# Third spectral layer: modes kept with the column mode outermost, from the convolution stage to the inverse stage

## The edit

`pass_conv` collects the four quarters of a sample in one tile, with the column mode b outside the row mode a, and stores them in one DMA. The mixing table is permuted on the host to match. In `mix_modes` the two halves of the 64 values of a slot are kept apart in Yb, so that a store writes one run of 4 KB for each sample and half. In the inverse, a partition of UT, which is one column mode, reads one run of 4 KB in each load, where it read 32 runs of 128 bytes. The first spectral layer (groups = 1) keeps its layout. The order of the row modes in F3 and G3 changes for G3 alone. In full but for the semaphore names and the waits on them:

```diff
@@ -718,13 +718,17 @@
         Rb = z.sb("R", [P, 2, SC, 64])
         Xb = z.sb("X", [P, 2, B, SC])
         XB = z.sb("XB", [P, 2, SC, 2, 16])
-        Yb = z.sb("Y", [P, 2, SLOTS, 64])
+        Yb = z.sb("Y", [P, 2, groups, SLOTS, 64 // groups])
         corr = z.sb("corr", [C, n, B])
         PS = z.ps("PS", [P, 8, 512])
         in_ = (z.sem("in0"), z.sem("in1"))
         out_ = (z.sem("out0"), z.sem("out1"))
         ready, mixed, low, high, step, blank = (z.sem(s) for s in ("ready", "mixed", "low", "high", "step", "blank"))
         block = z.enter_context(nc.Block())
+
+        def of_slots(par, upper):
+            banks = PS[:, 4 * par + 2 * upper:4 * par + 2 * upper + 2, :]
+            return banks.rearrange("p w (s k v) -> p k (w s) v", k=groups, v=64 // groups)
 
         @block.sync
         def _(sp):
@@ -778,8 +782,7 @@
 
                 after(dve, out_[par], i * 128)
                 dve.wait_ge(mixed, i * 4 + (2 * par + 2))
-                dve.tensor_copy(Yb[:, par, SLOTS // 2:].rearrange("p s v -> p (s v)"),
-                                PS[:, 4 * par + 2:4 * par + 4, :].rearrange("p k v -> p (k v)")).then_inc(high, 1)
+                dve.tensor_copy(Yb[:, par, :, SLOTS // 2:, :], of_slots(par, 1)).then_inc(high, 1)
 
             def turn(i, more):
                 for par in range(2):
@@ -820,15 +823,18 @@
                 for par in range(2):
                     after(act, out_[par], i * 128)
                     act.wait_ge(mixed, i * 4 + (2 * par + 1))
-                    act.activation(Yb[:, par, 0:SLOTS // 2].rearrange("p s v -> p (s v)"),
-                                   PS[:, 4 * par:4 * par + 2, :].rearrange("p k v -> p (k v)"), ACT.Copy)\
-                       .then_inc(low, 1)
+                    act.activation(Yb[:, par, :, 0:SLOTS // 2, :], of_slots(par, 0), ACT.Copy).then_inc(low, 1)
                     act.wait_ge(low, i * 2 + (par + 1))
                     act.wait_ge(high, i * 2 + (par + 1))
                     for j in range(4):
                         for h in range(2):
-                            act.dma_start(out[:, h, bass.ds((i * 2 + par) * SC + SLOTS * j, SLOTS), :],
-                                          Yb[32 * j + 16 * h:32 * j + 16 * h + B, par]).then_inc(out_[par], 16)
+                            mine = Yb[32 * j + 16 * h:32 * j + 16 * h + B, par]
+                            if groups == 1:
+                                act.dma_start(out[:, h, bass.ds((i * 2 + par) * SC + SLOTS * j, SLOTS), :], mine[:, 0])\
+                                   .then_inc(out_[par], 16)
+                            else:
+                                act.dma_start(out[:, h, :, bass.ds((i * 2 + par) * 4 + j, 1), :].squeeze(2),
+                                              mine.rearrange("e k s v -> e k (s v)")).then_inc(out_[par], 16)
 
             turn(0)
             with act.Fori(1, n // 2) as i:
@@ -1163,7 +1169,7 @@
         XR = z.sb("XR", [R, 2, T, NP, CG, NY])
         XP = z.sb("XP", [R, 2, CG, T, NP, NY])
         Zs = z.sb("Zs", [HALF, 2, P * C])
-        SO = z.sb("SO", [P, 2, 512])
+        SO = z.sb("SO", [P, 64, 32])
         Fr = z.sb("F", [R, T, P])
         Dc = z.sb("D", [HALF, 2, 64])
         rowstat = z.sb("rowstat", [R, 1, P])
@@ -1341,12 +1346,14 @@
                 last.then_inc(sem["zev_done"], 1)
 
             def keep_modes(e, quarter):
-                k = quarter % 2
                 act.wait_ge(sem["modes_ready"], e * 4 + (quarter + 1))
-                after(act, mst[k], e * 32 + 16 * (quarter // 2))
-                act.activation(SO[:, k, :], PS[:, 6, :], ACT.Copy).then_inc(sem["modes_out"], 1)
-                act.wait_ge(sem["modes_out"], e * 4 + (quarter + 1))
-                act.dma_start(d["spec3"][e, :, quarter * 512:quarter * 512 + 512], SO[:, k, :]).then_inc(mst[k], 16)
+                if quarter == 0:
+                    after(act, sem["modes_stored"], e * 16)
+                act.activation(SO[:, :, 8 * quarter:8 * quarter + 8], PS[:, 6, :].rearrange("p (a b) -> p b a", b=64),
+                               ACT.Copy).then_inc(sem["modes_out"], 1)
+                if quarter == 3:
+                    act.wait_ge(sem["modes_out"], e * 4 + 4)
+                    act.dma_start(d["spec3"][e], SO[:].rearrange("p b a -> p (b a)")).then_inc(sem["modes_stored"], 16)
 
             def body(e, prev, more):
                 for c in range(C):
@@ -1465,7 +1471,7 @@
     with Scope(nc, "e_") as z:
         X3 = z.sb("X3", [R, NLG, T, NP, LG, NY])
         OUT = z.sb("OUT", [R, 2, T, W, C])
-        UT = z.sb("UT", [P, 2, 32, 2, 32])
+        UT = z.sb("UT", [P, 2, 2, 32, 32])
         V = z.sb("V", [P, 4, 2, W])
         Di = z.sb("Di", [P, W])
         Gr = z.sb("G", [P, T, R])
@@ -1487,8 +1493,7 @@
             def load_modes(e, par):
                 for h in range(2):
                     for k in range(2):
-                        sp.dma_start(UT[64 * k:64 * k + 64, par, :, h, :],
-                                     d["y3"][e, h].rearrange("(a b) v -> b a v", b=64)[:, :, 32 * k:32 * k + 32])\
+                        sp.dma_start(UT[64 * k:64 * k + 64, par, h].rearrange("b a v -> b (a v)"), d["y3"][e, h, k])\
                           .then_inc(ys_in[par], 16)
 
             def sample(e, par, more):
@@ -1517,7 +1522,7 @@
                 for k in range(2):
                     half = slice(64 * k, 64 * k + 64)
                     last = pe.matmul(PS[:, 2 * (cp % 2) + k, 0:W],
-                                     UT[half, par].rearrange("b a h (q c) -> b (a h q) c", c=C // 2)[:, :, cp],
+                                     UT[half, par].rearrange("b h a (q c) -> b (h a q) c", c=C // 2)[:, :, cp],
                                      Di[half, :], start=True, stop=True)
                 last.then_inc(sem["vps_ready"], 1)
 
@@ -1621,6 +1626,8 @@
         t["D" + name] = D.T.reshape(2, HALF, n).transpose(1, 0, 2)
         t["Di" + name] = D
         out_rows = rows if name == "1" else np.arange(H).reshape(T, H // 2)
+        if name == "3":
+            a = np.arange(n, dtype=f)
         ang = 2 * np.pi * a[:, None, None] * out_rows[None] / H
         w = np.where(a == 0, 1.0, 2.0)[:, None, None] / np.sqrt(H)
         inv = np.stack([w * np.cos(ang), -w * np.sin(ang) * (a != 0)[:, None, None]], 1)
@@ -1659,7 +1666,8 @@
 def in_pairs(table):
 
     p, m, v = table.shape
-    return np.ascontiguousarray(table.reshape(p, m, 2, C // 2, 2).transpose(0, 1, 4, 2, 3).reshape(p, m, v))
+    pairs = table.reshape(p, m // 64, 64, 2, C // 2, 2).transpose(0, 2, 1, 5, 3, 4)
+    return np.ascontiguousarray(pairs.reshape(p, m, v))
 
 
 class Keep:
@@ -1721,7 +1729,7 @@
     for name, a in arrays.items():
         d[name] = nc.dram_tensor("in_" + name, a.shape, mybir.dt.from_np(a.dtype), kind="ExternalInput").ap()
     for name, shape in (("x1", (B, H, W, C)), ("x2", (B, ROWS2, NP, C, NY)), ("x3", (B, ROWS3, NP, C, NY)),
-                        ("spec1", (B, 16, P, 32)), ("y1", (B, 2, 512, 64)), ("spec3", (B, P, 2048)), ("y3", (B, 2, 2048, 64))):
+                        ("spec1", (B, 16, P, 32)), ("y1", (B, 2, 512, 64)), ("spec3", (B, P, 2048)), ("y3", (B, 2, 2, 64, 1024))):
         d[name] = nc.dram_tensor("tmp_" + name, shape, F32).ap()
     d["out"] = nc.dram_tensor("out", (B, H, W, C), F32, kind="ExternalOutput").ap()
     program(nc, B, d)
```

More of the change, by code:

```diff
@@ L1179, in pass_conv @@
         names = ("const_in", "setup", "n2_ready", "conv_ready", "relu_ready", "x3_ready", "xp_ready",
-                 "bn_read", "zps_ready", "zev_done", "modes_ready", "modes_out", "mst0", "mst1", "st_in", "st_out",
+                 "bn_read", "zps_ready", "zev_done", "modes_ready", "modes_out", "modes_stored", "st_in", "st_out",
                  "root_in", "root_out", "dve_step")
@@ L1184, in pass_conv @@
         x3in, x3out = ([z.sem(f"{s}{k}") for k in range(2)] for s in ("x3in", "x3out"))
-        mst = (sem["mst0"], sem["mst1"])
         NCONST = 5
@@ L1376, in _ @@
             turns(act, body)
-            for k in range(2):
-                act.wait_ge(mst[k], B * 32)
+            act.wait_ge(sem["modes_stored"], B * 16)
         @block.vector
```

## What the kernel has to compute

```python
def _gn(v, G=16, eps=1e-5): ...            # group norm over (H, W, C // G)

def _L3_conv_ref(x, R_real, R_imag):       # KX = KY = 64 modes kept
    R = R_real + 1j * R_imag               # (32, 32, 64, 64)
    xt = jnp.moveaxis(x, -1, -3)
    xd = jsp_fft.dct(xt, type=2, axis=-1, norm='ortho')
    xf = jnp.fft.rfft(xd, axis=-2, norm='ortho')
    xtr = xf[..., :kX, :kY]
    y = jnp.einsum('ijab,ejab->eiab', R, xtr)
    yp = jnp.pad(y, ((0, 0), (0, 0), (0, nXf - kX), (0, nY - kY)))
    yr = jnp.fft.irfft(yp, n=nX, axis=-2, norm='ortho')
    yd = jsp_fft.idct(yr, type=2, axis=-1, norm='ortho')
    return jnp.moveaxis(yd, -3, -1)

x = x + _L0_conv_ref(_gn(x), ...)          # x: (16, 224, 224, 32) f32; fractal measure: box sums, logs
x = x + _L1_conv_ref(_gn(x), ...)          # spectral layer with 32 x 32 modes, plus 1 x 1 map, ReLU
x = x + relu(conv7x7_depthwise(_gn(x), W) + b) * 2.25
x = x + _L3_conv_ref(_gn(x), L3_conv_R_real, L3_conv_R_imag)
```

## The kernel as it stood

| what | value |
|---|---|
| time, median of 3 runs | 7988.46 us (7974.54 to 7988.79) |
| the profiled execution, span | 7970.4 us |
| its own busy time: PE / DVE / ACT / POOL | 6708.9 (84%) / 5427.4 (68%) / 3991.1 (50%) / 334.4 (4%) us |
| its DMA traffic | 793681 packets, 1176.73 MB, mean 148 GB/s |
| packets under 512 B | 201842 |
| mixed modes into UT (e_UT<-tmp_y) | 64 DMAs of 256 KB, 4.0 us to landing (median) |
| mixed modes stored (tmp_y<-b_Y) | 160 DMAs of 128 KB, 3.0 us (both spectral layers) |
| modes stored by pass_conv (tmp_spec<-d_SO) | 64 DMAs of 256 KB, 2.1 us |
| image into the inverse (e_X<-tmp_x), out of it (out<-e_OUT) | 128 DMAs of 784 KB each, 15.5 and 15.0 us |

### Profiler output for the unedited kernel

How to read it: one execution, slowest core, us unless ns; L and a number is a source line. 1 busy time by engine, 2 the same in 40 slices (tenths; PEclk the granted TensorE clock), 3 DMA queues, 4 the chain that set the end, 5 groups by cost and what they waited for, 6 DMA issues and landing times. The chain is left out here.

```text
span 7970.4 us, 108046 instructions
## 1 busy us (share of the span) xinstructions
PE 6708.9 (84%) x35680; PEld 4239.3 (53%) x35680; DVE 5427.4 (68%) x10777; ACT 3991.1 (50%) x5926; POOL 334.4 (4%) x274
## 2 busy tenths in 40 slices
PE   5888888887888888849999979999999999636998
PEld 2444445444444445537777755565666666523443
DVE  7888888888888888755666665555555555366665
ACT  4777787777777777832222213434343434201211
POOL 0000000000000000001000000000000000000101
PEclk9899999888888898979999989999999999668999
DMA  1111111111111111156566667767676766399999
GB/s 79 71 71 70 71 66 42 48 59 71 71 71 71 71 71 71 34 160 207 194 198 206 209 219 177 179 165 178 163 182 164 180 166 170 108 331 282 319 330 306
DMA packets 793681, 1176.73 MB, mean 148 GB/s; under 512 B 201842, under 2 KB 683618, under 8 KB 780226
## 3 DMA queue, kind: packets, MB, share of 16 engines
q1 hardware_dynamic: 640450, 916.81, 38.0%
q10 hardware_dynamic: 133120, 140.54, 6.7%
q0 software_dynamic: 19712, 114.31, 3.6%
HBM read 706.59 MB, written 464.91 MB: 147 GB/s over the span
## 5 line engine op out<-in xcount | busy, mean ns | idle before, releaser
L451 PE MATMUL a_PS<-a_H,a_band 128*128 128x448 f32 x5120 | 2196.3, 586 | 354.4 <-DVE a_H L556 227.7
L451 PEld LDWEIGHTS a_PS<-a_H,a_band 128*128 128x128 f32 x5120 | 1026.4, 206 | 1374.1 <-issue 1095.8
L1263 PE MATMUL d_PS<-d_N,d_Bd 128*128 128x504 f32 x3072 | 1376.2, 600 | 80.2 <-ACT d_R L1370 56.8
L365 ACT ACTIVATE a_L<-a_PS,a_eps 128x896 f32<-128x896 f32 x1024 | 1024.8, 1001 | 444.6 <-PE a_PS L451 443.7
L1263 PEld LDWEIGHTS d_PS<-d_N,d_Bd 128*128 128x128 f32 x3072 | 577.5, 194 | 735.4 <-issue 731.8
L1446 DVE TENSOR_TENSOR d_X<-d_R,d_X 128x504 f32<-128x504 f32 x512 | 347.9, 679 | 878.0 <-ACT d_R L1370 878.0
L374 ACT ACTIVATE a_X<-a_L,a_alp 128x224 f32<-128x224 f32 x1024 | 816.4, 798 | 5.9 <-DVE a_L L565 5.9
L563 DVE TENSOR_TENSOR a_L<-a_L 128x1792 f32<-128x1792 f32 x256 | 517.6, 2022 | 361.4 <-ACT a_L L365 361.2
L1370 ACT ACTIVATE d_R<-d_PS,d_b 128x504 f32<-128x504 f32 x512 | 347.3, 681 | 781.9 <-PE d_PS L1263 673.2
L1121 DVE SCALAR_TENSOR_TENSOR c_XO<-c_PS,c_XC 128x128 f32<-128x128 f32 x1792 | 471.2, 409 | 317.8 <-PE c_PS L993 317.8
L1574 DVE TENSOR_TENSOR e_OUT<-e_PS,e_X 112x224 f32<-112x224 f32 x1024 | 430.4, 538 | 262.4 <-PE e_PS L1528 172.8
(11 more groups left out here) (188 smaller groups left out, 7604.4 us busy)
## 6 DMA issues: line engine op xcount, KB each, us to landing
d_X<-tmp_x SPq DMA_DIRECT2D x512, 252.0 KB, 5.0
a_X<-in_x SPq DMA_DIRECT2D x32, 3584.0 KB, 18.7
c_XC<-tmp_x SPq DMA_DIRECT2D x224, 512.0 KB, 4.5
tmp_x<-d_X SPq DMA_DIRECT2D x512, 204.8 KB
tmp_x<-a_X SPq DMA_DIRECT2D x32, 3136.0 KB, 18.9
tmp_x<-c_XO SPq DMA_DIRECT2D x128, 784.0 KB, 6.8
d_XR<-tmp_x ACTq DMA_DIRECT2D x256, 392.0 KB, 5.6
e_X<-tmp_x SPq DMA_DIRECT2D x128, 784.0 KB, 15.5
```

The source lines that it names most:

```text
L365: act.activation(out, PS[:, b0:b0 + 2, 0:2 * W], ACT.Ln, bias=eps[:, 0:1]).then_inc(sem["ln_done"], 1)
L451: last = pe.matmul(PS[:, 2 * (j % 2) + k, 0:2 * W], band[:, pos, :], Hb[:, u % 2, level, y1:y1 + HALF, :].rearrange("p y c -> p (y c)"), s ...
L1263: last = pe.matmul(PS[:, c % 2, 0:NW], Bd[:, c * 3 + s, :], N2[:, c % 4, :, s:s + NY], start=(s == 0), stop=(s == 2))
```

## Timing with the edit

Slower: a run takes 0.60% more time than it did.

The changed kernel takes 8036.56 us (median of 4 runs, 8007.09 to 8039.09) beside 7983.99 us for the kernel before (median of 4 runs, 7974.54 to 7988.79); the ratio is 1.0060, with an interval of 1.0042 to 1.0077, so some 34 to 61 us were lost. The forecast was a gain of 54 us. The profiled execution of the changed kernel was the fastest of its four, at 8007.1 us (the others 8035.7 to 8039.1); its trace is 35 us longer than that of before, and what the slower ones lost beyond that is not in it.

A forecast was written before the change was run, and what follows sets the result against it. The inverse was taken as held by waits at each sample's turn, then by TensorE's 38.5 us a sample. Terms 46 + 8 + 2 - 2 = 54 us off gave 7935 us, range 7912 to 7963.

The forecast's parts named there:

- off TensorE's path except after the last sample: Convolution: one 1 MB mode store replacing four of 256 KB would give back only about 2 us.
- The prediction's own counter-case: Convolution: strided evictions plus the late single store cost some 1.5 us a sample, giving about 8012 us; slower had chance 0.02.
- That the inverse waited for the issue of the loads: Inverse: short mode-load issue starts image loads about 17 us earlier and ends VectorE's wait; 14 x 3.3 = 46 us off.
- That the DMA engines would fit under TensorE's pace: Inverse: 13.9 MB a sample at TensorE's pace needs 361 GB/s; expected to fit narrowly, since single slices reach 420.
- The strongest counter-case named in the prediction: Inverse: DMA engines bound by bytes, 13.9 MB at 327 GB/s is 42 us, no gain; slower overall had chance 0.02.
- the mixing did not move: Mixing: little moves, as it already stores 4 KB packets (3840 packets, 15.74 MB) and its reads keep their runs.

## Review

### Why the prediction was wrong

**The store at the end of a sample is what made the kernel slower, and it was written off.** The prediction said that one 1 MB store in place of four of 256 KB is off TensorE's path except after the last sample, 2 us in all. TensorE does not wait for it, but it delays what TensorE waits for. At each of the 15 turns from one sample of the convolution to the next, ScalarE waits until the last image stores of the finished sample have landed, and only then goes on to reload them and to evict the convolution's PSUM banks; the mode store is issued in the same microsecond as those last image stores and shares the 16 DMA engines with them. With 1 MB there instead of 256 KB, the reloads start 12.2 us after the image stores' issue instead of 8.3 in one turn (the longest of the changed kernel): for 2 us the engines moved 0.68 MB of the mode store and only 0.05 MB for the queue of the image stores. TensorE's waits for ScalarE's ReLU rise from 56.8 to 91.0 us, 2.3 us a turn, and the stage from 2045.6 to 2081.3 us. With this store alone put into the kernel before, those waits are 90.1 us, the stage 2078.2 us, and the time rises from 7972.2 to 8008.2 us (ratio 1.0049, 1.0033 to 1.0066): about 39 of the 48 us that the ratio of the whole change comes to. With the store kept at 1 MB and issued behind the first reloads after the turn, the loss is gone (7975.0 against 7972.2 us, ratio 1.0005), and the stage takes 2029.3 us. The prediction's own counter-case put 1.5 us a sample on this store together with the evictions into strided rows; that was the right place, and of the two reasons the store is the one that is shown: an eviction takes 0.60 us in either form, and the loss went with the strided evictions kept. It sized the two at 24 us, and the store alone cost some 39.

The Trainium skill, page "DMA: Bandwidth & Descriptors", section "Issuing engines are not separate DMA queues", states that DMAs issued by different engines run on the same 16 DMA engines and interleave. The trace agrees: the mode store is issued by ScalarE, the image stores by SyncE, and the engines are full while both are in flight.

**That the inverse waited for the issue of the loads was read right in the trace and wrong in its cause.** The step was: the mode loads of 128-byte runs occupy the issuing queue for 20 us, the image loads come late behind them, and VectorE and then TensorE stop at each sample's turn; shorter issue, no wait, 46 us. The issue did become shorter, 2.5 to 15 us. The waits for the image rose all the same, from 89.4 to 116.2 us, because the DMA engines were the limit on either side of the change: 324 GB/s over 14 samples before, 322 after, and the image loads, issued earlier, landed later (20.5 us after issue instead of 15.5, in the median). Here a slow issue in front of full engines cost nothing.

**That the DMA engines would fit under TensorE's pace was the step that failed.** It needed 361 GB/s, and the prediction took that as possible since single slices reach 420 GB/s. Those are slices of 16 us inside the inverse; the slices of the page, 200 us each, do not pass 331. Nor were the small runs what held the other slices down: without them, in the changed kernel, slices of 14 us still swing between 216 and 422 GB/s. No stretch of several samples that was read reached more than 329 GB/s in any run. With the mode loads left out, 1.05 MB less for each sample, the inverse took 654.4 us instead of 713.7 and ran at TensorE's pace; with them read twice it took 803.3 us. The strongest counter-case named in the prediction, that the engines are bound and the inverse gains nothing, is what happened there.

**132,000 packets fewer bought no time.** The small runs were taken for expensive because there were many. In 550 us of the inverse the packets of the load queue fell from 154829 to 51786 for the same 96 MB, and the time they took of the 16 engines stayed, 68.2% and 67.6%. With the long runs alone in the kernel before, the time rose by 12 us (ratio 1.0015, 1.0005 to 1.0025; 7985.2 against 7972.2 us). The two parts, 39 and 12 us, add up to 51, within what was measured for the whole, 34 to 61 us. But the second part rests on that one comparison, and another speaks against it: with the short runs put back into the changed kernel the ratio to before was 1.0070 (1.0050 to 1.0090), no better than the changed kernel's 1.0060, and not the 1.0049 of the store alone. What makes up the rest of the loss beside the store, and why long runs should cost anything, stays open.

What did hold: the mixing did not move (326 and 325 us). The reason given for it, that it already stores packets of 4 KB, was misread: of the packets by which the prediction divided the bytes, half are writes of 4 bytes. The modes themselves went out in packets of 8 KB before (no packet of the mixing lay between 2 and 8 KB) and go out in 4096 packets of 4 KB now, and the mixing took no longer.

### What to carry to other kernels

Before merging small stores into one late one, look at what else is in flight when it is issued, and who waits for that: a transfer nobody waits for can delay one that an engine waits for, whatever queue issues it; here moving it behind the reload undid a loss of some 39 us. Where a stage's DMA share is full at a steady GB/s, judge a change by the rate over whole periods, not by the best slice; here neither a shorter issue nor fewer packets gave anything back, and only fewer bytes did. The cheapest test of what transfers hold back is to leave some of them out.

### What the runs showed of the hardware that was not expected

- Runs of 128 bytes into SBUF were no dearer than runs of 4 KB for the same bytes and the same partitions: 14 samples moved 324 GB/s with 8,192 short runs each and 322 GB/s with 256 long ones.
- A second read of 1.05 MB for each sample, in loads that write 64 partitions, cost 5.6 us (187 GB/s) in a stage that otherwise moved 322 GB/s; TensorE's granted clock fell from 0.97 to 0.93 in it, and the two causes were not parted.
- Two queues did not share the engines evenly: while the 1 MB store of ScalarE's queue passed, it moved 0.68 MB in 2 us and the SyncE queue, with its image stores still under way, 0.05 MB. From 6434 to 6437 us, ahead of it, the SyncE queue had moved 0.66 MB alone.
- The length of the DMA-bound inverse differed by 20 us between two executions with the same code in it (713.7 and 734.0 us), while the convolution stage repeated within 8 us (2045.6 and 2045.8 us with the quarter stores; 2074.5 to 2081.7 us in the five kernels with the late single store).
